# A graph layer and routed attention: the routed rows go through a DRAM scratch instead of 0/1 products, and the pipeline gets a fifth stage

**Profiler page.** The page is one execution under the profiler, slowest core; times in us unless marked ns, Lnnn a source line. Parts: engine busy times, 40 slices in busy tenths (PEclk is TensorE's granted clock), DMA queues, the critical chain, the costliest instruction groups (busy, mean ns, idle before and its releaser), DMA issues.

```text
span 1005.2 us, 28001 instructions
## 1 busy us (share of the span) xinstructions
PE 970.1 (97%) x10646; PEld 687.6 (68%) x10646; DVE 818.5 (81%) x2122; ACT 605.5 (60%) x1803; POOL 426.5 (42%) x521
## 2 busy tenths in 40 slices
PE   8779999999999999999999999999999999999975
PEld 4466677777766767776676777667777776777752
DVE  7798888888888888888888888888888888888754
ACT  2346666556666655666765566676555666665554
POOL 1332544444443444435344443544445444444332
PEclk9999999999999999999999999999999999999977
DMA  8405554665555446565544555555455555544342
GB/s 319 120 23 101 118 121 104 108 130 120 125 115 124 109 90 136 115 126 120 125 115 92 122 123 122 121 120 118 98 113 127 124 119 121 119 105 92 75 85 32
DMA packets 268804, 115.34 MB, mean 115 GB/s; under 512 B 236384, under 2 KB 244576, under 8 KB 268768
## 3 DMA queue, kind: packets, MB, share of 16 engines
q1 hardware_dynamic: 263584, 105.44, 45.6%
q0 software_dynamic: 4608, 8.39, 6.7%
q10 hardware_dynamic: 576, 1.05, 0.3%
HBM read 32.77 MB, written 25.17 MB: 58 GB/s over the span
## 4 chain that ended last, share of the span: by engine, by line
PE 88%; DVE 6%; ACT 4%; POOL 1%; DVEq 0%; issue 0%; POOLq 0%; ACTq 0%
PE bank L1025 78%; PE bank L1112 3%; PE bank L1258 2%; PE bank L1202 2%; ACT e L543 1%; PE bank L1052 1%; DVE w_max L681 1%; PE bank L1204 1%; PE bank L1141 1%; DVE w_lo L673 1%; POOL w_lo L431 0%; DVEq L731 0%; ACT w_hi L507 0%; ACT w_hi L518 0%; PE bank L1058 0%
## 5 line engine op out<-in xcount | busy, mean ns | idle before, releaser
L543 ACT ACTIVATE e<-bank,s_bias,unscale 128x128 f32<-128x128 f32 x512 | 228.9, 480 | 42.8 <-DVE s_bias L997 42.8
L439 POOL TENSOR_TENSOR e_s_lo<-e,e_s_hi 128x512 f16<-128x512 f32 x124 | 140.7, 1151 | 235.8 <-ACT e_s_hi L550 132.2
L476 POOL TENSOR_TENSOR xn_s_lo<-xn,xn_s_hi 128x512 f16<-128x512 f32 x62 | 72.5, 1188 | 153.6 <-DVE alpha_lo L673 150.0
L502 ACT ACTIVATE y_hi<-bank 128x512 f16<-128x512 f32 x64 | 38.1, 596 | 131.9 <-PE bank L1025 131.9
L543 ACT ACTIVATION_READ_ACCUMULATOR e<-bank,s_bias,unscale 128x1 f32 x512 | 116.9, 228 | 0.0
L1025 PE MATMUL bank<-sel_t_hi,w_hi 128*128 128x128 f16 x1024 | 100.1, 221 | 0.8 <-DVE sel_t_lo L879 0.8
L1025 PE MATMUL bank<-sel_t_hi,w_lo 128*128 128x128 f16 x1024 | 100.0, 221 | 0.0
L1025 PE MATMUL bank<-sel_t_lo,w_hi 128*128 128x128 f16 x1024 | 100.0, 221 | 0.0
L612 ACT ACTIVATE al_exp<-al_relu,al_bias,unscale 128x256 f32<-128x256 f32 x64 | 37.9, 592 | 102.2 <-DVE al_bias L921 102.2
L671 DVE TENSOR_TENSOR y_lo<-bank,y_hi 128x512 f16<-128x512 f32 x64 | 44.1, 691 | 62.2 <-ACT y_hi L502 61.6
L993 DVE TENSOR_REDUCE s_max<-bank 128x4 f32<-128x512 f32 x128 | 87.3, 682 | 0.4 <-PE bank L1258 0.4
(11 more groups left out here) (163 smaller groups left out, 2411.5 us busy)
## 6 DMA issues: line engine op xcount, KB each, us to landing
x_in<-in_x SPq DMA_DIRECT2D x32, 512.0 KB, 4.8
out<-x_mid SPq DMA_DIRECT2D x32, 512.0 KB, 3.1
adj_in<-in_adj_t SPq DMA_DIRECT2D x32, 256.0 KB, 2.9
e_t_hi<-e_s_hi SPq DMA_TRANSPOSE x124, 3.9
e_t_lo<-e_s_lo SPq DMA_TRANSPOSE x124, 2.4
w_raw<-in_gnn_wk_t ACTq DMA_DIRECT2D x4, 256.0 KB, 4.6
w_raw<-in_gnn_wq_t SPq DMA_DIRECT2D x4, 256.0 KB, 5.3
w_raw<-in_gnn_w SPq DMA_DIRECT2D x1, 1024.0 KB, 10.2
```

The costliest lines, as they stand in the source:

```text
L439: pool.tensor_tensor(e_s[1][:, i, :], e[:, i, :, :].rearrange("p k n -> p (k n)"), e_s[0][:, i, :], ALU.subtract).then_inc(e_lo_ready, 1)
L476: pool.tensor_tensor(xn_s[1][:, c, :], xn[:, c, :], xn_s[0][:, c, :], ALU.subtract)\
L502: act.activation(dst, src, ACT.Copy, scale=scale).then_inc(done, 1)
L543: last = act.activation(e[:, i, j, :], ps_scores[i][:, j * P:j * P + P], ACT.Exp, bias=s_bias[:, h:h + 1], scale=unscale_scores, accum_out ...
```

**Old kernel.**

| what | value |
|---|---|
| time, median of 3 | 1009.31 us (1007.05 to 1009.5) |
| the profiled execution | 1007.04 us, span 1005.2 us |
| PE busy | 970.1 us (97%) |
| DVE busy | 818.5 us (81%) |
| ACT busy | 605.5 us (60%) |
| POOL busy | 426.5 us (42%) |
| share of the chain that ended last | PE 88%, DVE 6%, ACT 4%, POOL 1% |
| granted PE clock, mean | 0.984 of full speed |

**Reference program.**

```python
def reference(x, adj, L0_gnn_weight, L0_gnn_wq, L0_gnn_wk, L0_ffn_Wg, L0_ffn_Wq, L0_ffn_Wk, L0_ffn_Wv, L0_ffn_Wo):
    # x (32, 256, 512), adj (32, 256, 256), weights (512, 512), Wg (512, 1)
    def _L0_gnn_ref(feature, graph, weight, wq, wk):
        output = jnp.einsum('bni,io->bno', feature, weight)
        q = jnp.einsum('bni,io->bno', feature, wq)
        k = jnp.einsum('bni,io->bno', feature, wk)
        alpha = jnp.einsum('bno,bmo->bnm', q, k)
        alpha = jnp.maximum(alpha, 0.0) * (graph != 0).astype(alpha.dtype)
        alpha = jax.nn.softmax(alpha, axis=1)
        return jnp.einsum('bnm,bmo->bno', alpha, output)

    def _L0_ffn_ref(token_inputs, Wg, Wq, Wk, Wv, Wo):
        B, N, D = token_inputs.shape
        C = int(N * 0.5)
        H, dh = 16, D // 16
        gate = jax.nn.sigmoid((token_inputs @ Wg)[..., 0])
        _, idx = jax.lax.top_k(gate, C)
        attn_in = jnp.take_along_axis(token_inputs, idx[..., None], axis=1)
        q = (attn_in @ Wq).reshape(B, C, H, dh)
        k = (attn_in @ Wk).reshape(B, C, H, dh)
        v = (attn_in @ Wv).reshape(B, C, H, dh)
        scores = jnp.einsum('bqhd,bkhd->bhqk', q, k) / jnp.sqrt(jnp.float32(dh))
        attn = jax.nn.softmax(scores, axis=-1)
        o = jnp.einsum('bhqk,bkhd->bqhd', attn, v).reshape(B, C, D) @ Wo
        gate_sel = jnp.take_along_axis(gate, idx, axis=1)
        out = jnp.zeros_like(token_inputs)
        return out.at[jnp.arange(B)[:, None], idx].set(o * gate_sel[..., None])
    x = x + _L0_gnn_ref(_layernorm(x, axis=-1), adj, L0_gnn_weight, L0_gnn_wq, L0_gnn_wk)
    x = x + _L0_ffn_ref(_layernorm(x, axis=-1), L0_ffn_Wg, L0_ffn_Wq, L0_ffn_Wk, L0_ffn_Wv, L0_ffn_Wo)
    return x
```

**Modification.** The 0/1 matrix, its 20 matmuls for a batch and their evictions go. The normalised rows of a batch now lie in one tile `routed_row` of 514 words a row: 512 fp16 high halves, 512 fp16 low halves, the gate logit and the token's number. DVE turns the rank into an integer, and POOL issues two indirect transfers that write the 256 rows to a DRAM scratch in order of rank. SP loads the first 128 rows of the scratch transposed, one transfer for the high and one for the low halves, and loads the picked logits and token numbers as two columns. There are two scratch buffers and two buffers of the transposed rows, and one of `routed_row`.

Each batch takes one more period than before: selection of batch t (same period as its graph layer), q, k and scores of t-1, exponentials and v of t-2, attention output and projection of t-3, and the add to the output of t-4. The lists of all engines are ordered anew, and the PSUM banks are dealt out anew: q and k have banks of their own, which the scores of the same period share later. In the first periods the preparation of the weights is spread over the periods differently. The diff, cut to its core:

```diff
+        token_id = [routed_row[:, c, DIM + 1:ROW].bitcast(i32) for c in range(TC)]
+        route = [nc.dram_tensor(f"route{i}", [TOKENS, ROW], fp32).ap() for i in range(2)]
+        route_s = [[r[0:PICKED, p * DIM // 2:(p + 1) * DIM // 2].bitcast(fp16) for p in range(2)] for r in route]
         z_junk = sb("z_junk", [P, TC, DIM], fp16)
-        z = sb("z", [P, TC])
-        z_near = sb("z_near", [P, TC])
-
-        z_id = sb("z_id", [P, 2, TC, 2], fp16)
         z_exp = sb("z_exp", [P, 1])
         z_den = sb("z_den", [P, 1])
         gate = sb("gate", [P, 1])
         gate_out = [sb(f"gate_out{i}", [P, 1]) for i in range(2)]
-        picked_id = [sb(f"picked_id{i}", [P, 1], i32) for i in range(2)]
...
+        rank_int = sb("rank_int", [P, TC], i32)
+        route_base = sb("route_base", [P, TC], i32)
+        sel_t = [pair(f"sel_t{i}", [P, KC, PICKED]) for i in range(2)]
         q_t = pair("q_t", [P, KC, PICKED])
         k_t = pair("k_t", [P, KC, PICKED])
...
-            period(BATCHES - 2, end - 1, 0, gnn=True, attn=True, tail=True, late=True, nxt=True)
-            period(BATCHES - 1, end - 1, 1, gnn=True, attn=True, tail=True, late=True, nxt=False)
-            period(BATCHES, end, 0, gnn=False, attn=True, tail=True, late=True, nxt=False)
-            period(BATCHES + 1, end, 1, gnn=False, attn=False, tail=True, late=True, nxt=False)
-            period(BATCHES + 2, end + 1, 0, gnn=False, attn=False, tail=False, late=True, nxt=False)
+            def full(t, half, par):
+                period(t, half, par, gnn=True, attn=True, tail=True, late=True, past=True, nxt=True)
+
+            def part(t):
+                period(t, t // 2, t % 2, gnn=t < BATCHES, attn=1 <= t <= BATCHES, tail=2 <= t <= BATCHES + 1,
+                       late=3 <= t <= BATCHES + 1, past=t >= 4, nxt=t < BATCHES - 1)
+
+            for t in range(6):
+                part(t)
+            with loop(3, BATCHES // 2 - 1) as half:
+                full(half * 2, half, 0)
+                full(half * 2 + 1, half, 1)
+            for t in range(BATCHES - 2, BATCHES + 4):
+                part(t)
 
...
+            def turn_picked(b):
+                sp.wait_ge(routed, b * 32 + 32)
+                if b > 1:
+                    sp.wait_ge(v_psum, b - 1)
+                for p in range(2):
+                    sp.dma_start_transpose(sel_t[b % 2][p][:, :, :], route_s[b % 2][p])\
+                        .then_inc(sel_t_loaded[b % 2], 16)
+
+            def load_picked(b):
...
-                        turn_e(1, t - 2, i, e_lo_ready)
+                    turn_picked(t - 1)
+                if late:
+                    turn_o(0, h, o_hi_ready)
                 if gnn and t + 2 < BATCHES:
                     sp.wait_ge(al_masked_ready, t + 1)
...
+                if turned:
+                    turn_e(1, f, 0, e_lo_ready)
+                    turn_e(0, f, 1, e_hi_ready)
+                    turn_e(1, f, 1, e_lo_ready)
                 if nxt:
                     turn_x(0, t, (t + 1) % 2, xn_hi_ready)
                     turn_x(1, t, (t + 1) % 2, xn_lo_ready)
-                if tail:
-                    turn_o(0, t - 2, o_hi_ready)
-                    turn_o(1, t - 2, o_lo_ready)
+                if gnn:
+                    sp.wait_ge(x_mid_ready, t * TC + TC)
+                    sp.dma_start(out_view[t], x_mid[t % 2][:, :, :]).then_inc(out_stored[t % 2], 16)
+                    if t + 2 < BATCHES:
+                        load_x(t + 2, t % 2)
+                if 0 <= f < BATCHES:
+                    load_picked(f)
+                if turned:
+                    for i in range(2, GROUPS):
+                        turn_e(0, f, i, e_hi_ready)
+                        turn_e(1, f, i, e_lo_ready)
 
             for t in range(BATCHES + 2):
-                period(t, gnn=t < BATCHES, attn=0 < t <= BATCHES, tail=1 < t <= BATCHES, nxt=t < BATCHES - 1)
+                period(t, gnn=t < BATCHES, attn=1 <= t <= BATCHES, turned=2 <= t <= BATCHES, late=t >= 3,
+                       nxt=t < BATCHES - 1)
...
-                    buf, before = slot(half, par, 3)
+                    for i in range(2):
+                        pool.wait_ge(o_sum_ready, h * 2 + i + 1)
+                        pool.tensor_tensor(
+                            o_norm[:, 8 * i:8 * i + 8, :], o_sum[:, 8 * i:8 * i + 8, :],
+                            o_rec[:, 8 * i:8 * i + 8].unsqueeze(2).to_broadcast([P, 8, DH]),
...
                         compute_op=ALU.add).then_inc(gated_added[buf], 16)
-                if attn:
-                    pool.wait_ge(xn2_lo_ready, (t - 1) * TC + TC)
-                if second(t):
-                    weight_low(4)
+                if late:
+                    pool.wait_ge(o_hi_ready, h + 1)
+                    pool.tensor_tensor(o_s[1][:, :], o_norm[:, :, :].rearrange("p h d -> p (h d)"), o_s[0][:, :],
+                                       ALU.subtract).then_inc(o_lo_ready, 1)
                 if tail and not final(t):
+                    e_low(f, 0)
+                    if gnn:
+                        pool.wait_ge(alpha_lo_ready, g * TC + TC)
                     for i in range(1, GROUPS):
-                        e_low(t - 2, i)
+                        e_low(f, i)
                 if nxt:
-                    inverse_std(0, t + 1, moments1_ready, var1_ready, rstd1_ready)
...
-                        .then_inc(o_lo_ready, 1)
-                if attn and not draining(t):
-                    e_low(t - 1, 0)
+                if gnn:
+                    inverse_std(1, g, moments2_ready, var2_ready, rstd2_ready)
+                    if tail:
+                        buf_f, half_f = slot(half, par, 2)
+                        pool.wait_ge(picked_loaded[buf_f], half_f * 16 + 16)
+                    pool.wait_ge(rank_int_ready, g + 1)
+                    pool.wait_ge(xn2_lo_ready, g * TC + TC)
+                    pool.tensor_tensor(rank_row[:, :], rank_int[:, :], route_base[:, :], ALU.add)\
+                        .then_inc(rank_row_ready, 1)
+                    pool.drain()
+                    for c in range(TC):
+                        pool.indirect_dma_start(route[par], bass.IndirectOffsetOnAxis(
+                            ap=rank_row[:, c:c + 1].bitcast(mybir.dt.uint32), axis=0), routed_row[:, c, :], None)\
+                            .then_inc(routed, 16)
 
             periods(period, pool.Fori)
...
+                    gate_exponential(h, buf_h, half_h)
+                if tail:
+                    if late:
+                        act.wait_ge(e_lo_ready, f * GROUPS)
+                    exponentials(f, 0)
+                if gnn:
                     xqk_high(0)
-                if attn:
-                    for c in range(TC):
-                        act.wait_ge(xn2_ready, a * TC + c + 1)
-                        act.activation(xn2_s[0][:, c, :], xn2[:, c, :], ACT.Copy).then_inc(xn2_hi_ready, 1)
-                if draining(t):
-                    gated_projection(h, 3)
-                if gnn and not second(t):
-                    xqk_high(0)
+                if tail:
+                    exponentials(f, 1)
+                if gnn:
+                    xqk_high(1)
+                if late and not final(t):
+                    attention_cross(h)
+                if tail:
+                    exponentials(f, 2)
+                    exponentials(f, 3)
+                if late:
+                    output_high(h)
                 if tail and not final(t):
-                    e_high(f, 2)
-                    e_high(f, 3)
-                if gnn:
-                    xqk_high(1)
+                    e_high(f, 0)
+                if first(t):
+                    xn_high()
+                    scale_weight(3, 2)
                 if second(t):
                     scale_weight(4, 3)
                 if gnn and not first(t):
...
+                if gnn:
+                    high(y[0][:, 1, :], ps_y[1][:, :], y_psum, g * TC + 2, y_hi_ready)
+                if tail and not final(t):
+                    e_high(f, 2)
+                    e_high(f, 3)
                 if nxt and not first(t):
                     xn_high()
...
+                    high(q_t[0][:, :, :].rearrange("p k n -> p (k n)"), ps_q[:, :], q_psum, a + 1, q_hi_ready)
+                if gnn:
+                    for c in range(TC):
+                        act.wait_ge(xn2_ready, g * TC + c + 1)
+                        act.activation(xn2_s[0][c], xn2[:, c, :], ACT.Copy).then_inc(xn2_hi_ready, 1)
+                if attn:
                     high(k_t[0][:, :, :].rearrange("p k n -> p (k n)"), ps_k[:, :], k_psum, a + 1, k_hi_ready)
+                if late and not final(t):
+                    gated_projection(h, buf_h, half_h)
+                if draining(t):
+                    attention_cross(f)
                 if final(t):
                     for i in (2, 3):
                         act.wait_ge(et_psum, i + 1)
```

(261 more changed lines are left out.)

501 lines of the change are left out of this document (190 added, 311 removed).

**Outcome.** Change in run time: +7.0%.

The kernel after takes 1078.95 us (median of 4, 1076.46 to 1080.48) against 1008.7 us before. The ratio is 1.0696 with a 95% interval of 1.0671 to 1.0722, so it is 7% slower.

A forecast was written before the change was run, and what follows sets the result against it. PE was taken to bound the kernel. Removed products, scratch at the end and filled gaps summed to 1009 - 32 + 7 - 4 = 980 us; the forecast said 982 us, range 968 to 1002.

The forecast's parts named there:

- the strongest way to the other side: Steady period: a ring of 30.1 us, 1 us over the old period, would make 1041 us; slower got 0.10.
- a longer GpSimd list: Steady period: POOL gains two indirect issues of 1.9 us each a batch, which could stretch the ring.
- the ring: Steady period: exponentials, graph softmax, graph message, q, k and scores close a ring, about 1.3 us under PE's 28.1 us.
- the slack: Steady period: the ring was reckoned about 1.3 us under PE's new period of 28.1 us.
- the chance of 0.10 given to slower: Whole kernel: chance 0.10 that it gets slower, against 0.86 faster and 0.04 within 0.3%.
- 1041 us: Whole kernel: time if the ring took 30.1 us a period, 1009 + 32.
- The removed products: PE's list: products with the 0/1 matrix go, 1.0 us a period, 32 us over 32 batches.
- hidden in the steady part, as forecast: Steady period: indirect issues and transposing loads have about half a period until the q products, so expected hidden.
- 7 us more for the scratch: End: last q products start an estimated 13 us after the logits instead of 6.1 us, so 7 us more.
- 4 us from more work to fill gaps: End: the fifth stage leaves about 10 us more PE work, some filling gaps; 4 us taken back.
- The estimate of 13 us through the scratch: End: last batch's logits to q products, with two 1.9 us issues, landing and transposed loads, 13 us.
- may gain or lose a little: Start of the kernel: may gain or lose a little, with no size given.

The follow-up runs named there:

- the kernel without the stall: The kernel after plus one wait that starts GpSimd's two 128x512 subtractions only when VectorE has made the graph softmax's bias: 1023.34 us, ratio 1.0148.

**Why the kernel is slower.**

**The main cause.** DVE's 128x2 operation that scales the bias of the graph softmax took 0.23 us before and 2.96 us after (2.9 to 3.1 us over the steady part). In the new order GpSimd runs two 128x512 subtractions back to back just then, where it was idle before, and they hold the operation until they end. The graph softmax, the message product and the scores of the same period follow in one chain, so PE waits 2.1 us in each period. The period grew from 29.1 to 30.6 us, which over the 28 periods from batch 3 to batch 31 is 41.6 of the 69.5 us by which the span grew. Two edits show the cause from two sides. The same result by a form that also writes an accumulator took 0.22 us and the kernel 1023.9 us; one more wait, which keeps the two subtractions behind the bias, gave 0.23 us and 1023.3 us. Both are 55 us or a little more under the 1078.95 us of the kernel after. A 128x512 GpSimd subtraction set beside the bias in the kernel before lengthened it from 0.23 to 0.49 us, up to the subtraction's own end. What the hardware shares is not seen in a trace. The Trainium skill, SBUF — State Buffer, section "Who interferes with whom", says that `tensor_scalar`, unless it also writes its accumulator, may enter a two-port mode and then contends with GpSimd for a shared pair of SBUF ports. The two forms behave by that rule here.

**The step that failed** is the strongest way to the other side: the forecast named a closed ring, exponentials at the head of ScalarE's list, then graph softmax, message and scores in one period, and reckoned it about 1.3 us under PE's new period of 28.1 us. It named a longer GpSimd list as what might stretch the ring, but had no price for VectorE being held by GpSimd. That hold added 2.7 us at the bias operation, 0.23 to 2.96 us, which uses up the slack and more. A second, smaller error lies in the ring itself. The period of 30.5 us less the 2.7 us leaves 27.7 to 27.8 us; the cured period of 28.7 us less the 1.0 us by which `alpha_hi` is held there leaves the same. So by this estimate the ring is 1 us longer than reckoned and the slack 0.4 us, not 1.3 us. The ring was the right place to look; the chance of 0.10 given to slower was too low for so small a slack in an order that changed on every engine. Its price was low too, 1041 us against 1079 us, since it put nothing on the two ends and 30.1 us on the period.

**The removed products.** The forecast took 1.0 us a period off PE's list, 32 us in all, and this term was right for the list. With the subtractions kept behind the bias the period is 28.7 us, of which PE gives 0.54 us to the wait for the low half of y; the list alone takes 28.2 us, against 29.1 us before. But the gain did not reach the time: the middle of the kernel is 11.7 us shorter over 28 periods, 0.42 us each, and the 0.54 us are nearly all of what is missing. They stand where the subtractions, moved behind the bias, hold the next operation, `alpha_hi`, which takes 1.59 us for its two parts and not 0.62 us. That this second hold costs the 0.54 us is read from the rows; no run took it away. The two loads and the two indirect transfers through the scratch were hidden in the steady part, as forecast: between 300 and 500 us PE waits for nothing but the low half of y.

**The end.** The forecast was 7 us more for the scratch, less 4 us from more work to fill gaps, so 3 us in sum. The last softmax mark lies 57.9 us from the end before and 76.1 us after, 18.2 us more. That the scratch lengthened the end of this kernel is refuted: with the last batch reading rows that were ready, the kernel took 1077.3 us, no measurable difference. PE waits 11.0 us, and later 7.1 us, for transposed attention outputs, because the extra stage puts making them behind ScalarE's exponentials, and PE's list has the projection ahead of the last q and k products. In the kernel without the stall, turning both orders around took these waits away and yet brought only 2.4 us, within the intervals: PE then waited 6.1 us for the scratch, and 4.7 us for something that the profile does not name. PE's clock does not tell the two ends apart, 0.81 on average after against 0.82 before. The estimate of 13 us through the scratch came out (12.6 us from logits to q products, once nothing else was in front), in part by luck, since it priced each indirect issue at 1.9 us and they took 1.0 us; that it would simply add to the old end was wrong. The stage moves work to the end but also a longer chain, and the filling did not pay.

**The start.** The forecast had "may gain or lose a little". It lost 9.7 us up to batch 3. PE waits 12.0 us for DVE's weight maxima in the kernel after and 2.2 us before, 8.7 us of them in one wait between batches 0 and 1. But that period grew by only 1.4 us. Some 7 us were lost between batches 2 and 3, where PE idles 6.8 us, longest (4.2 us) for the logits, and the granted clock averages 0.87 against 1.00. No run changed the start, so its cause stays open.

**In sum**, without the stall at the bias the kernel is still 1.5% slower than before: -11.7 us in the middle, +8.4 us at the start and +19.2 us at the end make the 16 us by which its span is longer. If the second hold could be taken away too, an estimate from the 0.54 us in 28 periods is 15 us less, about 1008 us, so the ends would use up the whole gain. No run shows this.

**What to carry to other kernels.**

A duration read from the old trace holds only beside the neighbours of the old trace: when an order changes, lay the new list of GpSimd over that of VectorE, and look at each SBUF-to-SBUF operation of VectorE on the path that closes the period, however small. An operation whose longest time is far above its median, as 1.78 us against 0.23 us here, has been caught once already. If one is caught, move the GpSimd work behind it or use a form that isn't held, and then look at the next operation, on which the stall may land. A deeper pipeline is paid for at both ends, with its own waits. With 32 periods, 28 us at the ends eats almost 0.9 us from each, so work out start and end from rows as carefully as the period.

**What the runs showed of the hardware.**

- A 128x2 VectorE operation was held for 2.7 us by two GpSimd subtractions that followed one another, with spans of 1.74 us each that together cover 412.40 to 415.25 us; it ended at 415.29 us and did not get in between them. The first was issued while an indirect transfer's issue still ran, so how the first half of a microsecond is shared is not shown. Moved, the same subtractions held a pair of 128x256 VectorE operations for 1.0 us.
- Not every GpSimd operation holds it. A power on 128x8 lasted 1.79 us around it, and the issue of an indirect transfer 1.62 us, and both left it at 0.23 us (GpSimd's spans are rough; the bias operation lies at least 0.4 us inside them on either side). The Trainium skill, SBUF — State Buffer, section "SBUF: two separate sides", has whichever starts first, the GpSimd instruction for one, hold the pair for its whole instruction; the subtractions agree with that (0.49 us, up to their end), the power doesn't, and the measurement decides.
- A short wait may cost twice. In most periods of the kernel after, PE's 2.1 us wait cost just that. In three of 28 the granted clock then fell for a moment and the period took 32.1 or 32.2 us and not 30.5 us. Busy time by stretch, two periods of it:

```profile
325.70:356.20 30.50, 28.37 (x310) 19.91 (x310) 25.34 (x59) 17.86 (x56) 15.05 (x20) 1.00 0.60 138
356.20:388.40 32.20, 29.99 (x311) 20.38 (x311) 25.68 (x59) 17.86 (x56) 15.18 (x20) 0.95 0.57 131
```

The clock of the second is 0.95 on average, so part of it ran at 1.2 GHz, and right behind the wait: the first two matmuls of the message product at 356.27 us took 1.01 us and not 0.59 us. The three kernels whose wait was 0.4 us had no such period. That the wait brings the clock down is likely from this but not shown, since 25 periods with a like wait kept it.
